# Gated cross-attention on one core: the opening loads joined by halves of the contraction, and the second x piece moved ahead of the folded gate weight

### What is the reference?

```python
memory_proj = jnp.einsum('bme,de->bmd', memory, W_mem)
scores = jnp.einsum('bnd,bmd->bnm', hidden_states, memory_proj) / jnp.sqrt(jnp.float32(D))
attn = jax.nn.softmax(scores, axis=-1)
memory_context = jnp.einsum('bnm,bmd->bnd', attn, memory_proj)
gate_input = jnp.concatenate([hidden_states, memory_context], axis=-1)
gate = jax.nn.sigmoid(jnp.einsum('bnf,df->bnd', gate_input, W_gate) + b_gate)
fused = hidden_states + gate * memory_context
return _rmsnorm(fused, norm_w)   # fused * rsqrt(mean(fused**2) + 1e-6) * norm_w
```

### What does the change do?

W_mem and x's first piece are laid out together in memory, so that each of two 512 KB transfers brings one half of the contraction (256 of the 512 features) of both. The second x piece is loaded third instead of fifth. ScalarE and VectorE split in the new order of arrival. TensorE multiplies both halves of q of the second piece directly after the first piece, ahead of all of `wga`; the first piece's q is written to the banks of `pT_ps` and `am_bank`, so that the second piece finds `q_ps` free. In the first group the second half of that q is no longer computed between the scores of batch 0 and the turn of its probabilities, and its split leaves the group too; the exponentials of batch 0 move behind the splits of memory 0, of two gate chunks and of the third x piece. The load of the transposed W_mem, which reuses the first buffer, waits for the first x piece's splits as well. The diff is cut to its core:

```diff
-        wm_raw = sb("wm_raw", [P, DC, E])
+        first_raw = sb("first_raw", [P, DC // 2 * (E + UNITS[0][1])])
...
-        wmT_raw = wm_raw[:].rearrange("p i e -> p (i e)").rearrange("p (c d) -> p c d", c=EC)
+        firsts = [first_raw[:], work[:, 4:6].rearrange("p s d -> p (s d)")]
+        wm_halves = [a[:, 0:DC // 2 * E].rearrange("p (i e) -> p i e", e=E) for a in firsts]
+        x0_halves = [a[:, DC // 2 * E:].rearrange("p (i n) -> p i n", i=DC // 2) for a in firsts]
+        wmT_raw = first_raw[:].rearrange("p (c d) -> p c d", c=EC)
...
+        first_ps = [pT_ps, am_bank]
...
-            sp.dma_start(wm_raw[:], wm_d).then_inc(wm_loaded, 16)
-            load_xT(0, 0)
+            sp.dma_start(firsts[0], first_d[:, 0]).then_inc(first_loaded, 16)
+            sp.dma_start(firsts[1], first_d[:, 1]).then_inc(xT_loaded[0], 16)
+            load_xT(0, 1)
             sp.dma_start(wgc_raw, wgT_d[:, DC:2 * DC]).then_inc(wgc_loaded, 16)
             load_memory(0, 0)
-            load_xT(0, 1)
             sp.dma_start(wgx_raw[:], wgT_d[:, 0:DC]).then_inc(wgx_loaded, 16)
             load_xT(0, 2)
             load_memory(1, 1)
 
             sp.wait_ge(wm_hi_ready, 2)
             sp.wait_ge(wm_lo_ready, 2)
+            sp.wait_ge(x0_hi_ready, 1)
+            sp.wait_ge(x0_lo_ready, 1)
+            sp.wait_ge(xT_hi_ready, 1)
+            sp.wait_ge(xT_lo_ready, 1)
...
+                    if first and b == 0:
+                        after_scores = []
...
+            def q_kind(bank, unit, half, chunks, left, right):
+
+                c, n = UNITS[unit]
+                for i in chunks:
+                    mm = pe.matmul(bank[:, 0:n], left[:, i, half * P:(half + 1) * P], right[:, i, c:c + n],
+                                   start=left is wm_hi and right is xT_hi and i == 0,
+                                   stop=right is xT_lo and i == DC - 1)
+                if right is xT_lo and chunks[-1] == DC - 1:
+                    mm.then_inc(q_done, 1)
 
             def first_q(chunks, left, right):
-
-                for e in range(EC):
-                    for i in chunks:
-                        mm = pe.matmul(q_ps[e][:, 0:n], left[:, i, e * P:(e + 1) * P], right[:, i, c:c + n],
-                                       start=left is wm_hi and right is xT_hi and i == 0,
-                                       stop=right is xT_lo and i == DC - 1)
-                    if right is xT_lo and chunks[-1] == DC - 1:
-                        mm.then_inc(q_done, 1)
+                for half in range(EC):
+                    q_kind(first_ps[half], 0, half, chunks, left, right)
...
+            opening, closing = chunks_of(OPEN, DC), chunks_of(CLOSE, DC)
             pe.wait_ge(wm_hi_ready, 1)
             pe.wait_ge(x0_hi_ready, 1)
-            first_q(chunks_of(OPEN, DC), wm_hi, xT_hi)
+            first_q(opening, wm_hi, xT_hi)
             pe.wait_ge(wm_lo_ready, 1)
-            first_q(chunks_of(OPEN, DC), wm_lo, xT_hi)
+            first_q(opening, wm_lo, xT_hi)
             pe.wait_ge(x0_lo_ready, 1)
-            first_q(chunks_of(OPEN, DC), wm_hi, xT_lo)
+            first_q(opening, wm_hi, xT_lo)
             pe.wait_ge(wm_hi_ready, 2)
             pe.wait_ge(xT_hi_ready, 1)
-            first_q(chunks_of(CLOSE, DC), wm_hi, xT_hi)
+            first_q(closing, wm_hi, xT_hi)
             pe.wait_ge(wm_lo_ready, 2)
-            first_q(chunks_of(CLOSE, DC), wm_lo, xT_hi)
+            first_q(closing, wm_lo, xT_hi)
             pe.wait_ge(xT_lo_ready, 1)
-            first_q(chunks_of(CLOSE, DC), wm_hi, xT_lo)
-
+            first_q(closing, wm_hi, xT_lo)
+
+            pe.wait_ge(x1_hi_ready, 1)
+            q_kind(q_ps[0], 1, 0, opening, wm_hi, xT_hi)
+            q_kind(q_ps[0], 1, 0, opening, wm_lo, xT_hi)
+            pe.wait_ge(x1_lo_ready, 1)
+            q_kind(q_ps[0], 1, 0, opening, wm_hi, xT_lo)
+            pe.wait_ge(xT_hi_ready, 2)
+            q_kind(q_ps[0], 1, 0, closing, wm_hi, xT_hi)
+            q_kind(q_ps[0], 1, 0, closing, wm_lo, xT_hi)
+            pe.wait_ge(xT_lo_ready, 2)
+            q_kind(q_ps[0], 1, 0, closing, wm_hi, xT_lo)
+            q_piece(0, 1, 1)
             wga_chunk(0)
             wga_chunk(1)
             score(0, 0)
-            c, n = UNITS[1]
-            pe.wait_ge(x1_lo_ready, 1)
-            pe.wait_ge(q_lo_ready, 1)
-            product(q_ps[0][:, 0:n], [(wm_hi[:, i, 0:P], wm_lo[:, i, 0:P]) for i in chunks_of(OPEN, DC)],
-                    [(xT_hi[:, i, c:c + n], xT_lo[:, i, c:c + n]) for i in chunks_of(OPEN, DC)], True, False)
-            pe.wait_ge(xT_hi_ready, 2)
-            pe.wait_ge(xT_lo_ready, 2)
-            q_piece(0, 1, 0, CLOSE)
             wga_chunk(2)
             wga_chunk(3)
             pe.wait_ge(ident_ready, 1)
 
-            group(0, False)
+            group(0, False, True)
...
-            act.wait_ge(wm_loaded, 16)
-            high(wm_hi[:, 0:half], wm_raw[:, 0:half]).then_inc(wm_hi_ready, 1)
-            high(wm_hi[:, half:DC], wm_raw[:, half:DC]).then_inc(wm_hi_ready, 1)
+            act.wait_ge(first_loaded, 16)
+            high(wm_hi[:, 0:half], wm_halves[0]).then_inc(wm_hi_ready, 1)
+            high(xT_hi[:, 0:half, c:c + n], x0_halves[0]).then_inc(x0_hi_ready, 1)
             act.wait_ge(xT_loaded[0], 16)
-            high(xT_hi[:, 0:half, c:c + n], raw_of(0, 0, half)).then_inc(x0_hi_ready, 1)
-            high(xT_hi[:, half:DC, c:c + n], raw_of(0, half, DC)).then_inc(xT_hi_ready, 1)
+            high(wm_hi[:, half:DC], wm_halves[1]).then_inc(wm_hi_ready, 1)
+            high(xT_hi[:, half:DC, c:c + n], x0_halves[1]).then_inc(xT_hi_ready, 1)
...
-            wgc_high(0)
-            wgc_high(1)
-            q_high(0, 0, 0)
-            q_high(0, 0, 1)
-            split_memT(0, 0)
             c, n = UNITS[1]
             act.wait_ge(xT_loaded[1], 16)
             high(xT_hi[:, 0:half, c:c + n], raw_of(1, 0, half)).then_inc(x1_hi_ready, 1)
             high(xT_hi[:, half:DC, c:c + n], raw_of(1, half, DC)).then_inc(xT_hi_ready, 1)
+            q_high(0, 0, 0, first_ps)
+            q_high(0, 0, 1, first_ps)
+            wgc_high(0)
+            wgc_high(1)
+            q_high(0, 1, 0)
+            split_memT(0, 0)
+            q_high(0, 1, 1)
             wgc_high(2)
             wgc_high(3)
-            act.wait_ge(padding_ready, 1)
-            exponentials(0, 0)
             split_mem(0, 0)
             wgx_high(0)
             wgx_high(1)
-            q_high(0, 1, 0)
             split_xT(0, 2)
+            act.wait_ge(padding_ready, 1)
+            exponentials(0, 0)
             split_memT(0, 1)
...
-            wgc_low(0)
-            wgc_low(1)
-            q_low(0, 0, 0)
-            q_low(0, 0, 1)
-            memT_low(0)
             c, n = UNITS[1]
             dve.wait_ge(x1_hi_ready, 1)
             low(xT_lo[:, 0:half, c:c + n], raw_of(1, 0, half), xT_hi[:, 0:half, c:c + n]).then_inc(x1_lo_ready, 1)
             dve.wait_ge(xT_hi_ready, 2)
             low(xT_lo[:, half:DC, c:c + n], raw_of(1, half, DC), xT_hi[:, half:DC, c:c + n]).then_inc(xT_lo_ready, 1)
-            maximum(0, 0)
+            q_low(0, 0, 0, first_ps)
+            q_low(0, 0, 1, first_ps)
+            wgc_low(0)
+            wgc_low(1)
+            q_low(0, 1, 0)
+            memT_low(0)
+            q_low(0, 1, 1)
             wgc_low(2)
             wgc_low(3)
             mem_low(0)
+            maximum(0, 0)
             wgx_low(0)
-            q_low(0, 1, 0)
...
-        "wm": chunked(w_mem),
+        "first": np.concatenate([chunked(w_mem).reshape(P, 2, DC // 2 * E),
+                                 by_unit(chunked(np.swapaxes(x.reshape(GROUPS, COLS, D), 1, 2)))[0, :, 0:DC * UNITS[0][1]].reshape(P, 2, -1)],
+                                axis=2),
```

More of the change, by code:

```diff
@@ L78, in y_slot_use, with build_gated_cross_attention @@
     return a_group * g + t // 2
-def build_gated_cross_attention(nc, x_d, xT_d, mems_d, wm_d, wmT_d, wgT_d, b_d, nw_d, out_d):
+def build_gated_cross_attention(nc, x_d, xT_d, mems_d, first_d, wmT_d, wgT_d, b_d, nw_d, out_d):
     ctx = ExitStack()
@@ L154, in build_gated_cross_attention @@
         wmT_loaded, vectors_loaded = sem("wmT_loaded"), sem("vectors_loaded")
-        wm_loaded, wgx_loaded, wgc_loaded = sem("wm_loaded"), sem("wgx_loaded"), sem("wgc_loaded")
+        first_loaded, wgx_loaded, wgc_loaded = sem("first_loaded"), sem("wgx_loaded"), sem("wgc_loaded")
         x0_hi_ready, x0_lo_ready = sem("x0_hi_ready"), sem("x0_lo_ready")
@@ L382, in fillers, with group @@
                 return (gates, [(gate_am, b - 2)], [(context, b - 2)])
-            def group(g, last):
+            def group(g, last, first=False):
                 for b in range(GROUP):
                     after_scores, after_probs, after_am = fillers(g, b, last)
+                    if first and b == 0:
+                        after_scores = []
                     if b > 0:
@@ L416, in warm_up @@
```

(36 more changed lines are left out.)

### Where does the old version spend its time?

The page is one execution under the profiler, slowest core; times in us unless marked ns, Lnnn a source line. Parts: engine busy times, 40 slices in busy tenths (PEclk is TensorE's granted clock), DMA queues, the critical chain, the costliest instruction groups (busy, mean ns, idle before and its releaser), DMA issues.

```text
span 298.3 us, 4924 instructions
## 1 busy us (share of the span) xinstructions
PE 288.5 (97%) x1638; PEld 249.7 (84%) x1638; DVE 191.3 (64%) x327; ACT 172.4 (58%) x364; POOL 161.3 (54%) x132
## 2 busy tenths in 40 slices
PE   6999999999999999999999999999999999999992
PEld 2989888878899988878899988878889898888881
DVE  3787657877564257777674247777667335777755
ACT  4786666556547555657635555656644756555442
POOL 0001754858926544866953645584981953555302
PEclk9999999999999999999999999999999999999997
DMA  7998366646461732747562451756644332543001
GB/s 289 421 321 208 103 239 225 212 135 219 140 220 48 269 112 66 238 152 251 177 210 105 133 186 64 263 175 212 217 140 151 128 116 104 166 153 105 37 35 70
DMA packets 15426, 50.83 MB, mean 170 GB/s; under 512 B 1712, under 2 KB 1968, under 8 KB 15152
## 3 DMA queue, kind: packets, MB, share of 16 engines
q1 hardware_dynamic: 15408, 50.60, 50.5%
HBM read 43.25 MB, written 7.34 MB: 170 GB/s over the span
## 4 chain that ended last, share of the span: by engine, by line
PE 87%; DVE 5%; DMA 3%; ACT 2%; issue 1%; DVEq 0%; POOL 0%; POOLq 0%; SPq 0%
PE gate_ps L275 34%; PE ctx_ps L275 14%; PE am_bank L275 11%; PE q_ps L275 11%; PE score_ps L275 11%; PE pT_ps L315 3%; DVE work L682 2%; PE am_bank L332 2%; DMA mems_raw<-in_mems 2%; DMA xT_raw<-in_xT 1%; PE q_ps L424 1%; ACT work L513 1%; DVE top L648 1%; DVE pT_lo L636 1%; ACT pT_hi L481 0%
## 5 line engine op out<-in xcount | busy, mean ns | idle before, releaser
L820 POOL TENSOR_TENSOR memT_lo<-mems_raw,memT_hi 128x752 fp32r<-128x752 f32 x30 | 55.9, 1862 | 78.3 <-ACT memT_hi L481 78.3
L820 POOL TENSOR_TENSOR mem_lo<-mems_raw,mem_hi 128x768 fp32r<-128x768 f32 x30 | 56.3, 1877 | 3.4 <-ACT mem_hi L481 3.3
L275 PE MATMUL gate_ps<-wgx_hi,xT_hi 128*128 128x512 f32 x112 | 44.6, 398 | 0.0
L275 PE MATMUL gate_ps<-wgx_hi,xT_lo 128*128 128x512 f32 x112 | 43.9, 392 | 0.0
L275 PE MATMUL gate_ps<-wgx_lo,xT_hi 128*128 128x512 f32 x112 | 43.8, 391 | 0.0
L604 ACT ACTIVATE am<-am_bank,share 112x256 f32<-112x256 f32 x32 | 15.2, 476 | 46.3 <-PE am_bank L275 46.3
L682 DVE SCALAR_TENSOR_TENSOR work<-work,x_rows 128x512 f32<-128x512 f32 (+1 forms) x29 | 41.5, 1435 | 0.6
L636 DVE TENSOR_TENSOR pT_lo<-pT_ps,pT_hi 128x336 fp32r<-128x336 f32 x32 | 16.2, 508 | 35.7 <-ACT pT_hi L481 35.7
L690 DVE SCALAR_TENSOR_TENSOR work<-work,rstd,norm_w 128x512 f32<-128x512 f32 (+1 forms) x29 | 35.5, 1226 | 1.0 <-POOL rstd L881 1.0
L506 ACT ACTIVATE probs<-score_ps,shift 112x375 f32<-112x375 f32 x32 | 18.4, 575 | 23.6 <-DVE shift L650 23.6
L838 POOL TENSOR_TENSOR guarded<-meansq,eps 128x1 f32<-128x1 f32 x27 | 5.2, 191 | 47.3 <-ACT work L513 47.3
(11 more groups left out here) (101 smaller groups left out, 728.7 us busy)
## 6 DMA issues: line engine op xcount, KB each, us to landing
mems_raw<-in_mems SPq DMA_DIRECT2D x32, 760.0 KB, 4.5
x_rows<-in_x SPq DMA_DIRECT2D x28, 256.0 KB, 4.8
out<-work SPq DMA_DIRECT2D x27, 256.0 KB, 5.1
xT_raw<-in_xT SPq DMA_DIRECT2D x8, 640.0 KB, 5.7
xT_raw<-in_xT SPq DMA_DIRECT2D x4, 512.0 KB, 5.0
work<-in_wgT SPq DMA_DIRECT2D x1, 1024.0 KB, 6.3
x_rows<-in_wgT SPq DMA_DIRECT2D x1, 1024.0 KB, 10.8
wm_raw<-in_wm SPq DMA_DIRECT2D x1, 512.0 KB, 3.6
```

What stands on the lines that cost most here:

```text
L275: mm = pe.matmul(out, left, right, start=first and i == 0, stop=last and i == n - 1)
L820: return pool.tensor_tensor(out, in_, high.bitcast(F32), ALU.subtract)
```

### What were the times without the change?

| | before |
|---|---|
| median of 3 runs | 299.85 us (299.72 to 300.52) |
| profiled execution, its own time | 300.09 us |
| span of the profiled execution | 298.3 us |
| busy: TensorE / VectorE / ScalarE / GpSimd | 288.5 / 191.3 / 172.4 / 161.3 us |
| chain that ended last, by engine | TensorE 87%, VectorE 5%, DMA 3%, ScalarE 2% |
| DMA | 50.83 MB, 170 GB/s over the span |

### What did the forecast say?

The prediction took TensorE to be bound first by the opening loads, then by itself, so an earlier first product should reach the end: 299.85 - 0.75 = 299.1 us, range 298.6 to 299.8.

### What happened to the run time?

About level: a run takes 0.38% less time than it did.

Over 21 runs each, the changed kernel took 300.51 us in the median (298.80 to 301.83) and the kernel before 301.49 us (299.72 to 303.16): a ratio of 0.9962, with a 95% interval from 0.9947 to 0.9978. The medians lie 0.98 us apart; by the ratio, which draws on all the runs, the change takes off 1.14 us (0.0038 of 301.5; 0.66 to 1.6 by the interval). The median of before is itself 1.6 us above the one that the prediction started from, which rested on three runs. The profiled execution of the changed kernel took 300.22 us, with a span of 298.3 us, the same span as the profiled one of before.

What follows compares the result with a forecast made beforehand.

Steps and rivals of the forecast that it cites:

- the forecast mechanism: Opening: TensorE's first real product starts earlier, at about 5.6 instead of 6.37 us; the gain reaches the end unless a wait swallows it.
- The size, 0.75 us: Opening: joint halves land at 4.33 us, two splits end at about 5.5, TensorE starts at about 5.6: 0.75 us gained.
- 299.85 us as a fixed base: Whole kernel: the time before the change is taken as 299.85 us, and 0.75 is subtracted to give 299.1 us.
- TensorE's products stay the same in number and size: TensorE, whole kernel: its products are unchanged by the change, so the sum is 299.85 - 0.75 = 299.1 us.
- The loads: Opening loads: landing in issue order at about 0.41 KB per ns; first joint transfer at 4.33 us, second x piece near 7.1.
- keep ahead: After the first piece's products, ending at about 8.7 us: ScalarE and VectorE stay ahead of TensorE by some tenths.
- The rival: Opening: overlapping transfers leave second x piece at 11.49 us; 3.6 us lost against 0.75 won, 302.7 us; slower by over 0.3%: 0.08.
- The direction: Whole kernel, chances: faster by over 0.3% 0.33, within 0.3% 0.59, slower by over 0.3% 0.08.

### Why was the prediction right about the gain and wrong about the time?

The main cause of the measured time, 300.51 us instead of the forecast 299.1, is the base: the kernel before, taken as 299.85 us, has a median of 301.49 us, for the most part because TensorE can work the opening at half of its pace. With four more warm-up products in front that same kernel took 300.23 us against 301.31, a ratio of 0.9974 (0.9956 to 0.9992).

The gain itself came, at a ratio of 0.9962 (0.9947 to 0.9978), and the forecast mechanism is seen at work. With the first transfer carrying half of the contraction of both operands, TensorE starts 0.5 to 0.6 us earlier (5.84 us against 6.37 in the two profiles), and with the second x piece ahead of the gate weight it has something to multiply until that weight lands. The joint transfers alone are not enough: with them TensorE started at 5.80 us, then waited 1.49 us for the gate weight, and the ratio was 0.9992 (0.9973 to 1.0011). With the order alone it started at 6.49 us, and the ratio was 0.9985 (0.9963 to 1.0006), which is clear neither of 1 nor of the whole change. So how much of the gain the order brings by itself is open; an estimate from its one trace, with the time that the slow pace cost there taken off, is 0.3 us.

- **The size, 0.75 us.** The forecast took it from the earlier start alone. It lies within the measured 0.66 to 1.6 us, in part by luck: the start came 0.53 us earlier, what the order saves was not in the sum, and what the late second piece costs was not either. In one execution of each kernel, both with more warm-up products, at full pace from the first product and without a later wait for the load of memory 3 (the memory of the fourth batch), the changed one was 0.51 us ahead when TensorE turned to the first probabilities, and 0.33 us at the end; in a second execution of the changed kernel at full pace it was only 0.21 us ahead at that point. The fastest executions lie 0.8 us apart: 299.57 to 299.64 us for the kernels that start near 6.4 us, 298.77 to 298.80 for the changed one. How the 1.14 us divides between the start, the order, the pace of TensorE and the wait for memory 3 is not settled; single executions move by more than that.
- **The step that failed: 299.85 us as a fixed base.** The forecast subtracted 0.75 us from the median of three runs and sized its range for the difference alone. The kernel before takes anything from 299.6 to 303.2 us, and over 21 runs its median was 301.49; 299.1 us with a range of 298.6 to 299.8 was below what either kernel does on average. The three runs are among the four fastest of the 21, which chance alone would give about once in 330 draws; what set them apart is not recorded. The missing term is the pace of TensorE in the opening. "TensorE's products stay the same in number and size" is true, but their time is not the same: the 24 products of the first piece took 2.94 us in the profile before, 4.33 in the one after and 5.26 in one with the order alone. Four more warm-up products in the kernel before, which leave all loads and products in their places, lowered it to 0.9974 (0.9956 to 0.9992) and its slowest run from 302.71 us (of 29) to 301.02 (of 12). Three more in the changed kernel took it to 0.9927 (0.9908 to 0.9947). So of the 1.46 us between the 299.85 taken and the 301.31 of the plain kernel beside that run, the warm-up products gave back 0.8 (by the ratio) to 1.08 us (by the medians). The rest is open.
- **The loads.** The forecast had the first joint half land at 4.33 us and, at 0.41 KB per ns, the second x piece near 7.1. In the three profiles of the whole change they came at 4.55 to 4.63 and 7.9 to 8.4. Each joint transfer reads every other 4 KB of a common array, and from 3.5 to 4.5 us the DMA engines moved 295 to 311 GB/s, in all four traces with that layout; with the halves one behind the other it was 422 GB/s, and the second x piece was there at 7.18 us. So ScalarE and VectorE do not "keep ahead": in one execution at full pace TensorE's twelve products of the second piece's first half took 2.10 us (8.87 to 10.97) instead of the 1.76 us (9.26 to 11.02) that they take with the halves one behind the other, 0.34 us given back to waits for VectorE's remainders; in another they took 2.26 us (9.00 to 11.26). In the changed kernel's own profile that does not show, because the first piece's products were slow enough for the piece to arrive in time. The Trainium skill, page "DMA: Bandwidth & Descriptors", section "Latency and other measured facts", tells of copies that slow down at row pitches of 2 MiB and more; no run here has such a pitch, the rows here are 8 KB apart, and a loss shows at that size too.
- **The rival.** Overlapping transfers that leave the second x piece at 11.49 us, for 302.7 us: it did not happen. Issued third, the piece landed third, at 8.42 us in the profile of the change.
- **The direction.** Faster by over 0.3% was given a chance of 0.33 and came with 0.38% (0.22 to 0.53); the mechanism's 0.25% was just short of that bound.

### What carries over to other kernels?

An earlier start is worth only what the next operand lets through: look up when the second and the third input land before moving the first, and move them together. Where a difference of a quarter of a per cent is forecast, take the base from many executions, and ask first what makes them differ; here four more idle products at the start did two thirds as much for the time (0.0026) as the whole change (0.0038), each known to about 0.0015 to 0.002. Two transfers that each read half of every row of one array are not the same load as two contiguous ones; laid one behind the other the halves came at 422 GB/s instead of about 300, though no run shows that this shortens the kernel.

### What did the runs show of the hardware that was not expected?

- TensorE's pace in the opening is not fixed by the program. With the same eight warm-up products from 1.20 to about 4.7 us, the first real products ran at full pace after 1.74 us of idleness in one execution (before) and after 1.00 us in another (joint transfers alone), and at the level of 1.2 GHz for 3.1 us after 1.05 us (the change) and for over 5 us after 1.70 us (order alone). The traces record the granted clock only from its rise to full speed, at 4.33 us, 4.68, 9.00 and 12.60 in these four; the rows show 1.00 ahead of it too, so there the pace has to be read from the starts of the products. In the four executions with 11 or 12 warm-up products the rise came between 4.60 and 7.05 us.
- Transfers that read every other 4 KB of a common array cut the loads to 295 to 311 GB/s, against 422 to 434 GB/s in the same window for contiguous ones of the same size.
- The load of memory 3, the same 760 KB in the same place of the program, took from 4.6 to 6.0 us from one execution to the next, and TensorE waited up to 0.4 us in one piece behind the longest of them. Where the load took 4.6 to 5.1 us (three executions) TensorE went from the second turn of the probabilities to the fourth in 15.4 us; where it took 5.7 to 6.0 us (five, the profiled one of before among them) ScalarE waited for it and TensorE took 15.8 to 16.2.
